# The graph weight ahead of the edge sum, with a rebuilt combine and routing, in a graph, attention and experts layer

**Trace summary.** The page is one execution under the profiler, slowest core; times in us unless marked ns, Lnnn a source line. Parts: engine busy times, 40 slices in busy tenths (PEclk is TensorE's granted clock), DMA queues, the critical chain, the costliest instruction groups (busy, mean ns, idle before and its releaser), DMA issues.

```text
span 1469.6 us, 24883 instructions
## 1 busy us (share of the span) xinstructions
PE 1122.0 (76%) x5733; PEld 893.6 (61%) x5734; DVE 898.1 (61%) x2426; ACT 406.5 (28%) x1394; POOL 782.6 (53%) x758
## 2 busy tenths in 40 slices
PE   0496768367676777777777768971799999999994
PEld 0495545234343434556556537771699999999994
DVE  7765788656777676666766747888444444444441
ACT  0003556121111112223222205523233333333331
POOL 5002555477777777777777766800244444444431
PEclk9999788666878777987888968955799999999997
DMA  6000010133333333333333332379222222222223
GB/s 164 0 1 1 1 58 0 32 87 100 99 99 98 100 100 101 100 99 99 99 99 100 100 94 75 98 233 314 59 36 36 36 36 37 39 36 38 38 36 102
DMA packets 78776, 113.27 MB, mean 77 GB/s; under 512 B 27373, under 2 KB 60369, under 8 KB 78546
## 3 DMA queue, kind: packets, MB, share of 16 engines
q0 software_dynamic: 31872, 72.62, 20.1%
q1 hardware_dynamic: 46866, 40.22, 8.9%
HBM read 95.26 MB, written 20.74 MB: 79 GB/s over the span
## 4 chain that ended last, share of the span: by engine, by line
PE 50%; DVE 19%; POOL 10%; issue 9%; DMA 7%; DVEq 2%; ACT 2%; POOLq 1%; ACTq 0%; SPq 0%
PE ps L1074 14%; PE ps L1083 13%; POOL arena_w L1339 4%; PE ps L856 4%; PE ps L951 4%; DVE arena_b L381 3%; POOL arena_b L1339 3%; PE ps L977 3%; DVE arena_b L382 3%; PE ps L863 3%; DMA arena_w<-y_table,idx_g 3%; PE ps L883 2%; DMA arena_b<-y_table,idx_g 2%; PE ps L987 2%; DVE arena_b L541 2%
## 5 line engine op out<-in xcount | busy, mean ns | idle before, releaser
L1339 POOL DMA_INDIRECT arena_w<-y_table,idx_g x224 | 227.8, 1017 | 84.1 <-issue 38.4
L1339 POOL DMA_INDIRECT arena_b<-y_table,idx_g x216 | 219.2, 1015 | 65.8 <-issue 35.0
L1387 POOL DMA_INDIRECT x_rows<-arena_w,token_of x56 | 108.8, 1944 | 228.8 <-DVE arena_w L819 217.4
L541 DVE TENSOR_TENSOR arena_b<-arena_b,ps 128x256 f32 (+1 forms) x440 | 154.7, 418 | 106.1 <-PE ps L951 90.1
L1074 PEld LDWEIGHTS ps<-arena_w,arena_b 128*128 128x128 f32 x1792 | 210.8, 193 | 2.8
L1074 PE MATMUL ps<-arena_w,arena_b 128*128 128x128 f32 x1792 | 211.0, 276 | 0.0
L951 PE MATMUL ps<-arena_w 128*128 128x256 f32 x448 | 161.3, 481 | 58.6 <-DMA arena_w<-y_table,idx_g 37.0
L1083 PE MATMUL ps<-arena_b,arena_w 128*128 x896 | 202.5, 379 | 0.0
L1246 ACT ACTIVATE arena_w<-ps,arena_b 128x128 f32<-128x128 f32 x448 | 128.0, 369 | 268.7 <-PE ps L1074 268.7
L951 PE MATMUL ps<-arena_b 128*128 128x256 f32 x432 | 156.0, 487 | 51.9 <-DMA arena_b<-y_table,idx_g 28.4
L1167 ACT ACTIVATE idx_g<-arena_a 128x1 int32 x440 | 85.8, 203 | 364.2 <-DMA arena_w<-y_table,idx_g 170.7
(11 more groups left out here) (218 smaller groups left out, 1578.3 us busy)
## 6 DMA issues: line engine op xcount, KB each, us to landing
arena_b<-in_L_ffn_W SPq DMA_DIRECT2D x1, 8192.0 KB, 27.4
arena_a<-in_L_ffn_W SPq DMA_DIRECT2D x1, 8192.0 KB, 23.2
arena_w<-y_table,idx_g POOLq DMA_INDIRECT x224, 2.8
x_rows<-arena_w SPq DMA_DIRECT2D x27, 128.0 KB, 1.7
arena_b<-y_table,idx_g POOLq DMA_INDIRECT x216, 2.8
x_rows<-arena_b SPq DMA_DIRECT2D x1, 3200.0 KB, 21.3
out_x<-x_rows SPq DMA_DIRECT2D x1, 3125.0 KB, 11.8
arena_b<-in_x SPq DMA_DIRECT2D x1, 3072.0 KB
```

Of the source, the lines that this page charges most:

```text
L541: V.tensor_tensor(block_h, block_h, step_sum(u), ALU.add).then_inc(added, 1)
L1339: G.indirect_dma_start(out=rows_of[half][u], out_offset=None, in_=y_table, in_offset=bass.IndirectOffsetOnAxis(ap=idx_g[:, at:at + 1], axi ...
L1387: G.indirect_dma_start(out=x2_rows, out_offset=bass.IndirectOffsetOnAxis(ap=token_of[:, t:t + 1], axis=0), in_=yt[b], in_offset=None, boun ...
```

**Old kernel.**

| | before |
|---|---|
| median of the runs | 1471.72 us |
| span of the profiled execution | 1469.6 us |
| TensorE busy, 900 to 950 us | 50.00 of 50 us, granted clock 1.00 |
| TensorE busy, 950 to 1000 us | 32.41 of 50 us, granted clock 0.55 |
| TensorE busy, 1000 to 1020 us | 1.70 of 20 us, granted clock 0.50 |
| TensorE busy, 1020 to 1040 us | 5.25 of 20 us, granted clock 0.50 |
| TensorE busy, 1040 to 1060 us | 18.21 of 20 us, granted clock 0.82 |
| POOL busy, VectorE busy, whole span | 782.6 us, 898.1 us |

**Computes.**

```python
xn = _layernorm(x)
# graph part
deg = segment_sum(ones, src, N)
dinv = where(deg > 0, rsqrt(deg), 0)
h = segment_sum((dinv[src] * dinv[dst])[:, None] * xn[dst], src, N)
h = h @ W + b
gnn = where(h >= 0, h, 0.2 * h)
# linear attention with 8 heads, two layer norms, a dense part: mix(xn)
x = x + gnn + mix(xn)
# experts: the best 2 of 8, by softmax(xt @ Wr + br), xt = _layernorm(x)
x = x + sum over the two experts of weight * (gelu(xe @ W1[e] + b1[e]) @ W2[e] + b2[e])
# with xe = layernorm(xt) * ln_g[e] + ln_b[e]
```

**Change tried.**

- The normalised node tile is multiplied with the graph weight in pass 1, and the product, scaled by `dinv` on its way out of PSUM, is what the table in HBM holds. `h` starts at the bias, and the other `dinv` is applied in the add of each edge step. There is one sum, `h_all`; `h_odd` is gone.
- In the edge sum the 0/1 matrix of the group after next is made between the adds of a group. x is loaded once and x + attention result is made in the second half of the edge sum.
- After the edge sum the tiles go in 5 parts of 5: VectorE does leaky, POOL adds x + attention result, VectorE takes the moments, TensorE turns the part and multiplies it with the router's weight, from which its column mean has been taken. The second normalisation and the scores are worked out from those moments.
- The routing chain picks the two largest scores without the full softmax, and its 0/1 matrices are made from bfloat16. The two tables are stored in 5 parts each, and the experts' weights are loaded earlier.

The core of the diff:

```diff
-            inv_sqrt(ch, deg, deg[:, :], 0.0)
-            ch.link(V.tensor_tensor(dinv[:, :], deg[:, :], has[:, :], ALU.mult))
-
-            V.tensor_tensor(y_scale[:, :], rstd[:, :], dinv[:, :], ALU.mult).then_inc(s_dinv, 1)
-            V.tensor_tensor(y_shift[:, :], shift[:, :], dinv[:, :], ALU.mult).then_inc(s_dinv, 1)
+            inv_sqrt(ch, deg[:, :], deg[:, :], 0.0)
+            V.tensor_tensor(dinv[:, :], deg[:, :], has[:, :], ALU.mult).then_inc(s_dinv, 1)
...
+            def hot_rows(half, u, tile, block):
+                V.tensor_scalar(hot_of[half][u], iota[:, 0:P], block_at[:, ds(block, 1)],
+                                src_f[:, ds(tile, 1)], ALU.add, ALU.is_equal).then_inc(hot_ready, 1)
+
+            def sum_step(g, u, block):
+                if u or i_is_late(g):
+                    dve.wait_ge(added, g * R + u)
+                block_h = h_all[:, ds(block * D, D)]
+                V.scalar_tensor_tensor(out=block_h, in0=step_sum(u), scalar=deg[:, ds(block, 1)], in1=block_h,
+                                       op0=ALU.mult, op1=ALU.add).then_inc(added, 1)
+
             def make_hots(g, half):
 
-                at_tile, at_block = group_at(g)
+                at_tile, at_block = group_at(g, at_hot)
                 for u in range(R):
-                    V.tensor_scalar(hot_of[half][u], iota[:, 0:P], block_at[:, ds(at_block[u], 1)],
-                                    src_f[:, ds(at_tile[u], 1)], ALU.add, ALU.is_equal).then_inc(hot_ready, 1)
+                    hot_rows(half, u, at_tile[u], at_block[u])
+
+            def sums_and_hots(g, half):
+
+                sum_block = group_at(g, at_sum)[1]
+                hot_tile, hot_block = group_at(g + 2, at_hot)
+                dve.wait_ge(summed, g * R + R)
+                for u in range(R):
+                    sum_step(g, u, sum_block[u])
+                    hot_rows(half, u, hot_tile[u], hot_block[u])
...
+                V.tensor_tensor(tile_of(x_base, t), tile_of(x_base, t), ln2b_r, ALU.add).then_inc(b_in, 1)
...
+            def add_mix(c, b, t):
+                w0 = work[b][0]
+                dve.wait_ge(b_in, t + 1)
+                c.link(V.scalar_tensor_tensor(out=w0, in0=tile_of(xn_all, t), scalar=mv_flat[:, ds(t * 2, 1)],
+                                              in1=ln2g_r, op0=ALU.subtract, op1=ALU.mult))
+                c.count(V.scalar_tensor_tensor(out=tile_of(x_base, t), in0=w0, scalar=rstd[:, ds(t, 1)],
+                                               in1=tile_of(x_base, t), op0=ALU.mult, op1=ALU.add))
...
+            def leaky(c):
+                part = tiles_at(h_all, c)
+                V.scalar_tensor_tensor(out=part, in0=part, scalar=0.2, in1=part,
+                                       op0=ALU.mult, op1=ALU.max).then_inc(c_lk, 1)
+
+            leaky(0)
+            for c in range(UPS):
+                if c + 1 < UPS:
+                    leaky(c + 1)
+                dve.wait_ge(c_x2, c + 1)
+                for t in range(c * UP, (c + 1) * UP):
+                    V.bn_stats(stats[:, t, :], tile_of(h_all, t)).then_inc(c_st, 1)
+                dve.wait_ge(c_st, (c + 1) * UP)
+                for t in range(c * UP, (c + 1) * UP):
+                    last = V.bn_aggr(mv[:, t, :], stats[:, t, :])
             c = Chain(dve, s_tile, base[0])
+            c.link(last)
+            c.count(V.tensor_scalar(nw_v[:, 0:NT], mv[:, :, 1], EPS, None, ALU.add))
+            c.link(V.tensor_scalar(nw_v[:, NT:2 * NT], mv[:, :, 1], 1.0 + EPS, EPS * EPS, ALU.mult, ALU.add))
+            newton(c, rstd2[:, :], 2 * NT)
+            V.scalar_tensor_tensor(out=nw_a[:, 0:NT], in0=mv[:, :, 0], scalar=-1.0, in1=rstd2[:, NT:2 * NT],
+                                   op0=ALU.mult, op1=ALU.mult).then_inc(s_means, 1)
...
+            ch.link(V.tensor_copy(tile_b[:, :], slot_i[:, :]))
+
+            dve.wait_ge(c_lg, 1)
+            for k in range(2):
+                mine = slice(k * NT, (k + 1) * NT)
+                hi = slot_hi[k].rearrange("p (t two x) -> p t two x", two=2, x=XT)
+                ch.count(V.tensor_tensor(hi[:, :, 1, :], tile_b[:, mine].unsqueeze(2).broadcast_to([P, NT, XT]),
+                                         iota_b[:, 0:XT].unsqueeze(1).broadcast_to([P, NT, XT]), ALU.is_equal))
                 V.tensor_tensor(slot_lo[k].rearrange("p (t n) -> p t n", n=P),
-                                part_f[:, :].unsqueeze(2).broadcast_to([P, NT, P]),
-                                slot_iota.unsqueeze(1).broadcast_to([P, NT, P]),
+                                part_b[:, mine].unsqueeze(2).broadcast_to([P, NT, P]),
+                                iota_b[:, :].unsqueeze(1).broadcast_to([P, NT, P]),
                                 ALU.is_equal).then_inc(s_hots, 1)
-                ch.link(V.tensor_single_scalar(nw_i[:, :], slot_i[:, :], 7, ALU.logical_shift_right))
-                ch.link(V.tensor_copy(slot_f[:, :], nw_i[:, :]))
-                hi = slot_hi[k].rearrange("p (t two x) -> p t two x", two=2, x=XT)
...
-                        last = T.matmul(bank(4 + b)[:, o * P:(o + 1) * P], wkv(k, o * P, P),
-                                        nT[b][:, k * P:(k + 1) * P], start=(k == 0), stop=(k == KC - 1))
+                        T.matmul(bank(4 + b)[:, o * P:(o + 1) * P], wkv(k, o * P, P),
+                                 nT[b][:, k * P:(k + 1) * P], start=(k == 0), stop=(k == KC - 1))
+                for k in range(KC):
+                    last = T.matmul(bank(4 + b)[:, D:2 * D], nT[b][:, k * P:(k + 1) * P],
+                                    gw_sb[:, k * D:(k + 1) * D], start=(k == 0), stop=(k == KC - 1))
                 last.then_inc(m_qkv[b], 1)
...
+            def turn_tiles(c):
+                if c > 1:
+                    pe.wait_ge(c_T2, 3 * (c - 1))
+                pe.wait_ge(c_x2, c + 1)
                 for k in range(KC):
+                    for u in range(UP):
+                        at = (c * UP + u) * D + k * P
+                        last = T.transpose(turned_at(c, k, u), h_all[:, at:at + P], ident[:, :])
+                last.then_inc(c_tp2, 1)
+
+            def score_tiles(c):
+                pe.wait_ge(c_T2, 3 * (c + 1))
+                half = UP * P // 2
                 for k in range(KC):
+                    mine = wr_c[:, k, c * UPS * E:(c + 1) * UPS * E]
+                    for s in range(2):
+                        last = T.matmul(bank(6 + s)[0:UPS * E, 0:half], mine,
+                                        xT[c % 2][:, k * UP * P + s * half:k * UP * P + (s + 1) * half],
+                                        start=(c == 0 and k == 0), stop=(c == UPS - 1 and k == KC - 1))
+                last.then_inc(c_sT, 1)
+
+            turn_tiles(0)
+            pe.wait_ge(c_wr, KC)
+            for c in range(UPS):
+                if c + 1 < UPS:
+                    turn_tiles(c + 1)
+                score_tiles(c)
+            pe.wait_ge(c_sTc, 2)
+            for u in range(UP):
+                last = T.transpose(bank(0)[:, u * UPS * E:(u + 1) * UPS * E], scoresT[0:UPS * E, u * P:(u + 1) * P],
+                                   ident[0:UPS * E, 0:UPS * E])
+            last.then_inc(c_lg, 1)
+
+            full, tail_e = (NT - 1) * E, slice((NT - 1) * E, NE)
+            pe.wait_ge(s_hot, 2)
+            for to, mat in ((3, below_b), (1, ones_b)):
+                for n, cols in ((P, slice(0, full)), (TAIL, tail_e)):
+                    for hot in (hot1, hot2):
+                        last = T.matmul(bank(to)[:, cols], mat[0:n, :], hot[0:n, cols],
+                                        start=(hot is hot1), stop=(hot is hot2))
+            last.then_inc(s_rank, 1)
...
-                A.activation(y_all[:, ds(t * D, D)], xt, ACT.Identity, bias=y_shift[:, ds(t, 1)],
-                             scale=y_scale[:, ds(t, 1)]).then_inc(s_y, 1)
...
+                A.activation(y_all[:, ds(t * D, D)], bank(4 + b)[:, D:2 * D], ACT.Copy,
+                             scale=dinv[:, ds(t, 1)]).then_inc(s_y, 1)
+
+            act.wait_ge(s_reps, 4 * 16)
+            A.activation(h_all.rearrange("p (t d) -> p t d", d=D), gb_r.unsqueeze(1).broadcast_to([P, NT, D]),
+                         ACT.Copy).then_inc(s_hinit, 1)
...
+            act.dma_start(w1_all.rearrange("p (e k f) -> p e k f", e=E, k=KC),
+                          ffn_w1.rearrange("e (k p) f -> p e k f", p=P)).then_inc(s_w1, 16)
+
+            for c in range(UPS):
+                act.wait_ge(c_tp2, c + 1)
+                if c > 1:
+                    act.wait_ge(c_sT, c - 1)
+                at = 3 * (c % 2)
+                last = xT[c % 2].rearrange("p (k u) -> p k u", k=KC)
+                for k in range(KC):
+                    A.activation(last[:, k, 0:4 * P], bank(at + k), ACT.Copy).then_inc(c_T2, 1)
+                A.activation(last[:, :, 4 * P:5 * P], bank(at + 2)[:, 0:KC * P].rearrange("p (k u) -> p k u", k=KC),
+                             ACT.Copy).then_inc(c_T2, 1)
```

(167 more changed lines are left out.)

298 lines of the change are left out of this document (81 added, 217 removed).

**Forecast.** POOL was taken to pace the edge sum, with the gain behind it: 88 us less there, 17 us more ahead of and in the edge sum, about 71 us saved. Likeliest 1401 us, between 1384 and 1421; faster 0.95.

**After the run.** The edit saved 4.6% of the run time.

The kernel after takes 1403.01 us in the median of four runs, the kernel before, run beside it, 1470.95 us: ratio 0.9539, 95% interval 0.9522 to 0.9556, some 68 us less. One of the four runs, 1630.05 us at a mean granted clock of 0.648 against 0.852 to 0.863 in the others, is left out of the ratio. The profiled executions have spans of 1400.2 and 1469.6 us.

| | before | after | change of the stage | forecast |
|---|---|---|---|---|
| first gather of the edge sum | 297.29 | 290.60 | -6.7 | +13 |
| last add of the edge sum ends | 884.87 | 891.98 | +13.8 | +4 |
| first gather of the experts | 1037.14 | 968.34 | -75.9 | -88 |
| end | 1469.6 | 1400.2 | -0.6 | 0 |

What follows compares the result with a forecast made beforehand.

Steps and rivals of the forecast that it cites:

- TensorE's transposes and score products: Pass behind the edge sum: 10 transposes and 4 score products per part, 5 to 7 us, slower than POOL's 3.3 us.
- The graph products in pass 1 would move the first stage out by 13 us: Ahead of the edge sum: two products per tile, 0.405 us each, about 15 of 25 tiles on the chain, some 13 us.
- VectorE has room in the edge sum for three more operations per tile, at 4 us: Edge sum, second half: three operations of some 0.42 us per tile fit; 4 us allowed for banks coming free later.
- The pace of the gathers: Edge sum: POOL sets the pace, 1.015 us per gather plus 0.30 us idle, about 580 us for 440, unchanged.
- 88 us less behind the edge sum: Edge sum's end to first expert gather: three passes become one over 5 parts, gather near 952 instead of 1040.
- 39 us to the scores: Behind the edge sum, which ended at 885.9 us before: scores near 925, TensorE's parts taking 25 to 35 us in all.
- 27 us for the routing chain: After the scores: some 35 operations of 0.2 to 0.4 us plus slot comparisons, about 27 us more.
- the table ready by then: Before the first expert gather: table stored in parts while scores are made, should be done, so POOL need not wait.
- The experts: no change: From the first expert gather to the end: forecast change of 0 us.
- The way to a slower end that the forecast named: Edge sum: interleaved adds and 0/1 rows make VectorE the pace, 55 groups add 94 us; slower had chance 0.04.
- the 12.3 that the forecast gave without a row: Edge sum, slower case: 12.3 us per group at VectorE's pace instead of 10.6.
- The 1482 us it named for this case: Whole kernel, if VectorE and not POOL paced the edge sum: time near 1482 us.

**Why the prediction was right, and where its terms were not.**

The kernel became 68 us faster, as forecast (1403.0 us measured, 1401 forecast), because the stretch between the edge sum and the experts' first gather shrank from 152.3 to 76.4 us. That is the rebuilt combine and routing, not the graph weight's new place taken alone and not the engine of the add: the weight ahead of the edge sum in the old kernel gave 1483.5 us, 12.7 us slower than the old kernel, and the new kernel with the add of x + attention result on VectorE took 1403.9 us, as with POOL. Before, three passes over 25 tiles (combine, second normalisation, scores) took 108.7 us, from 884.9 to 993.5 us; now one pass over five parts takes 30.7 us, from the last add to the scores. In the first of the three passes the chain of waits went through POOL's three operations per tile (49% of it from 884 to 950 us); in the new pass it goes through TensorE's transposes and score products (62% of it from 892 to 923 us) rather than POOL's adds (22%), as the forecast had it. The routing chain, from the scores to the lists, went from 41.6 to 30.6 us, and POOL's wait for the table behind the lists from 2.0 to 15.1 us. What the weights' earlier loads and the stores in parts gave wasn't tried alone. What the rebuilt combine would take with the graph product still in it wasn't tried, so the two parts aren't priced apart in that direction: the new combine has no place for that product.

Point by point:

- **The graph products in pass 1 would move the first stage out by 13 us: wrong.** (15 tiles with two products of 0.405 us are 12.2 us, not 13.) That they lie on the chain was right (0.86 us per tile, 12.1 us in all). But leaving them out of the new kernel moved the first edge gather by 0.8 us only, to the later side, and putting them into the old one moved it by 2.4 us; neither is more than the 3.6 us by which four traces of one and the same first stage differ. The step that failed took each term on the chain as time added at the end. Where the products are missing, VectorE's sort stands on the chain in their place: from 122 us to the first edge gather TensorE holds 76.9 us of the chain with the products and 60.8 without them, VectorE 75.8 and 91.1. TensorE's other products also became shorter with them, since the lower clock came less often: the pair of 512-column products on the chain is above 2 us in 3 of 14 entries with the graph products, in 6 of 11 without them, and the granted clock from 125 to 250 us is 0.93 and 0.86. How much the sort hides and how much the clock gives back, the runs don't tell apart.
- **The first stage became 6.7 us shorter instead.** A term was missing: a POOL memset of 5.43 us had held up one VectorE operation of the sort for 5.28 us, and the change drops it. Put back, it makes TensorE's products that count each node's edges end 4.2 us later (117.9 us, 113.7 without it, 118.2 in the old kernel), and the kernel takes 1406.3 us, 3.3 more. The first edge gather comes 1.9 to 5.5 us later, by which trace of the same first stage it is set against, so what is left over of the 6.7 us isn't assigned. The Trainium skill, page "SBUF — State Buffer", section "Who interferes with whom", says that VectorE in a mode with two ports and GpSimd shut each other out for a whole instruction; the trace agrees: the operation, 0.29 us where no memset runs, began 0.3 us after the memset and ended with it. That it ran in such a mode no run shows; the sort's operations with two inputs kept their 0.42 to 0.43 us beside the memset when it was put back.
- **VectorE has room in the edge sum for three more operations per tile, at 4 us: wrong, 13.8 us.** The pace of the gathers stayed (1.32 us each), as forecast, but VectorE fell behind them. From 690 us on it hardly waits for TensorE any more. This is from the waits of the new kernel's VectorE from 690 to 892 us (who waited for what: us in total, times, longest):

```profile
DVE arena_b L547 <- issue: 27.9, 19, 1.8
DVE arena_b L547 <- DVE arena_b L547: 4.4, 11, 0.4
DVE arena_b L547 <- PE ps L1014: 3.1, 3, 2.3
```

  The debt is paid when POOL has finished: the last add ends 19.3 us after the last gather's start, 7.9 us before the change, and 6.7 us in the new kernel without those three operations; that kernel's edge sum takes 586.0 us instead of 601.4, and it is done in 1389.1 us. The room that was read from VectorE's idle time (97 us over the edge sum) was the wrong measure: 0.066 us more per add (484 ns against 418), some 1.5 us of issue in front of a group of adds (27.9 us over 19) and some 1.4 us for the three operations used it up.
- **88 us less behind the edge sum: the right cause, 12 us too much.** The forecast had 39 us to the scores (measured 30.7), 27 us for the routing chain (30.6), and the table ready by then (15.1 us of waiting); it also took the old stage at 154 us, which was 152.3. The step that failed is the table's. The lists were ready at 953.3 us and POOL's first expert gather started at 968.3 us, when the store of the gates had landed. The 8 MB load of the experts' second weights, started at 916.9 us on ScalarE's queue, shared the DMA engines with the five stores, and SyncE took until 957.97 us to issue the store of the gates behind them. With the load behind that store, the first expert gather comes at 953.6 us, and the kernel takes 1394.1 us; 6 of the 14.7 us are given back because the load then stands in the way of the first expert tiles. The Trainium skill, page "DMA: Bandwidth & Descriptors", section "Queues, rings and completion order", says that each DMA engine takes turns between the queues that have work; the trace fits that: the five stores of the table were issued in 33.33 us beside the load and in 11.72 us without it. The turns themselves no run shows.
- **The experts: no change, right.** From their first gather to the end it is 432.5 us before and 431.9 after.

The way to a slower end that the forecast named, VectorE instead of POOL setting the pace of the whole edge sum at 94 us, came true in its last part only, and cost the 13.8 us above: from 690 to 870 us a group of eight adds took some 11.0 us, not the 12.3 that the forecast gave without a row, against POOL's 10.6. The 1482 us it named for this case leave out its own 13 us for the graph products. Errors of -20, +10 and +12 us in three terms met in a total that is 2 us off: the sum was good by luck, the main term by its mechanism.

**What to carry to other kernels.**

A stretch of small steps per tile is worth more as one pass over larger parts than with one step moved elsewhere: the passes went from 108.7 to 30.7 us, the move alone cost 12.7 us. Before an engine's idle time is spent, look at what its period has left between two waits, issue time included, and at what is left to do when the pacing engine stops: the backlog shows there (19.3 us against 6.7). And when a load is moved earlier to hide it, check which small store on the chain shares the DMA engines with it (15.1 us of waiting and 8.9 us of the kernel's time here).

**What the runs showed of the hardware that was not expected.**

- Less work on TensorE can make it slower. With the turns and graph products taken out of the old combine, the granted clock stood at 0.50 of 2.4 GHz (the 1.2 GHz level) from 905 to 965 us, where the old kernel had 1.00 from 905 to 945 us, and a tile took 3.15 us instead of 2.58; what kept the clock low isn't shown. And in pass 1, 50 more products moved the first edge gather by -0.8 and +2.4 us in the two kernels, within the 3.6 us of the traces' own spread. The engine's records count 20.00 of 20 us as busy in both combines; only the granted clock tells them apart.
- VectorE's leaky operation over 1280 columns took 1.48 us with no POOL operation beside it (in the kernel with that add moved to VectorE) and 2.04 to 2.29 us where it began beside POOL's add, here in order of time in the kernel after:

```profile
903.34 2.90 POOL L1427 TENSOR_TENSOR arena_b<-arena_b 128x1280 f32<-128x1280 f32 x1 [1.43 <-DVE arena_b L728]
...
905.30 2.29 DVE L728 SCALAR_TENSOR_TENSOR arena_b<-arena_b 128x1280 f32<-128x1280 f32 x1
```

  The add ended at 906.24 us, and the leaky operation 1.35 us after it.

- The comparison that makes the 3200-column 0/1 matrix took 3.484 us with both inputs in bfloat16 and 3.493 us with both in float32: the narrower inputs brought nothing for this operation, whose inputs are both broadcast.
